# Sixteen-head attention: the causal mask of the late queries' row maximum moved from TensorE to VectorE, and the norm of a later sequence moved within VectorE's order

## The chip, the core and the metric

The kernel is one program on one core of a Trainium2 chip. A core has a matrix engine (TensorE, PE in the profile, with its weight loads shown as PEld), a vector engine (VectorE, DVE), a scalar engine (ScalarE, ACT), GpSimd (POOL) and an engine that issues transfers (SyncE, SP). They run their own instruction streams and meet through semaphores. Matrix products land in PSUM; everything else lies in SBUF. The metric is the device time of one execution in microseconds (us), as the median of the runs.

## The reference, cut to what matters

The program computes a whole network of eight stages, each reading and adding to `x`. Two of them use the sixteen-head attention that is changed: the first stage (called a0 here) and the four layers of the third (a1). Both work on 32 sequences of 256 tokens with 128 features, 16 heads of 8.

```
a0:  x = x + where(isnan(out), 0, out),  out = attn(layernorm(x)) @ w_out.T + b_out
     scores = einsum('bhqd,bhkd->bhqk', q * 8**-0.5, k) + causal_bias     # -inf where key > query
a1:  for l in range(4):
         xn = ln(h);  h = h + attn(xn) @ Wo.T + bo;  h = h + ffn(ln(h))
     scores = (einsum('bhqd,bhkd->bhqk', q, k) + rel_shift(einsum('bhqd,ld->bhql', q + u, r))) * 8**-0.5
     scores = where(key > query, NEG, scores)
both: attn = softmax(scores) ; out = einsum('bhqk,bhkd->bhqd', attn, v)
```

## The kernel before, in words

`attention()` serves both stages: a0 with `rel=False`, a1 with `rel=True`, where the relative positions are folded into extra rows of q and k. It is a software pipeline over the 32 sequences, written out by hand. Each engine has its own block and walks through the same steps `n` = -5 to 32 (`fours`: five loop turns of four steps and the rest unrolled). In step `n` the engines work on several sequences at once: the norm of sequence n+5 on VectorE (`ln_stats`, `ln_apply`, L67), the transposes and projections of n+4 on TensorE, the maximum of each score row of n+2 (the *max pass*), its transposition for n+1, scores, exponentials and values of n, and the normalisation and output projection of n-1.

**The max pass.** A softmax needs the maximum of each row of scores. TensorE forms the scores once with queries on the partitions (`maxima`, L562) in 12 *units* a sequence, u = 3 gr + c for four groups `gr` of four heads. With c = 0 a unit holds the first 128 queries of four heads against the first 128 keys; with c = 1 or 2 it holds the last 128 queries of two heads against all 256 keys. A unit fills one of two PSUM banks (`unit[u % 2]`). The last matmul of a unit (L564) adds `maskq`, a large negative number above the diagonal, over the last 128 keys of each head, and signals `unit_pe`. VectorE takes the maximum over keys, negated, into `mx` with one instruction (`reduce`, L362) and signals `red_done`, for which TensorE waits two units later, ahead of refilling the bank. The negated maxima are split into two bf16 parts (`mparts`, L396 and L397), transposed by TensorE (L643), sent through DRAM and put as two more rows into `sq`, so that the second pass over the scores (`scores`, L580 to L591, keys on the partitions) comes out with the maximum subtracted. ScalarE takes the exponential of a group (L468), GpSimd sets what lies above the diagonal to zero for three of four groups (`affine_select`, L306 and L307), and TensorE multiplies by the values (L610, L612) into `pctx`, which is copied to `ctxp`.

**Order on VectorE in a step** (`step`, the VectorE block): unit 0, `mparts`, units 1 and 2, statistics of the norm, units 3 and 4; in a0 the guarded add of sequence n-2 (L369 to L371), in a1 `u1` and `u2` (L413, L415), which read the projection L653; units 5 and 6; `rec` and `cn` (L424, L425), the context divided by its sums; units 7 and 8; `ln_apply` (L67, two instructions, `xn`); units 9 to 11; in a1 the residual add (L439).

**Order on TensorE in a step:** scores(0), transposes of xn, unit 0, values of n-1, units 1 and 2, the projection L635, the transposed maxima (L643), scores(1), unit 3, values(0), unit 4, in a1 L653, unit 5, transposes of `ctxp` (L665), scores(2), unit 6, values(1), unit 7, the value projection, unit 8, transposes of `cn` (L686), scores(3), unit 9, values(2), unit 10, output projection (L698, L701), unit 11. TensorE waits for `c_taken` (after L425) ahead of L686 and for `u_taken` (after L415) ahead of the value projection.

**Beside them on GpSimd:** the selects, the splitting of projections into bf16 parts (L332 the largest step), the reciprocal square root of the norm and, in a0, an addition that clears `guard`. SyncE issues all transfers; `Kept` holds what stays loaded for a stage (`sk`, `vaug`, the masks, `turn` for a1), and `loaded` counts its transfers; TensorE waits for them ahead of its first unit, VectorE in a1 ahead of its first `u1`.

Of the kernel before, what the change touches and what calls it, by code (L numbers as in the profile page):

```python
# [15 lines left out]
P = 128  # L16
# [142 lines left out]
def attention(nc, core, tag, store, eps, w, kept, layer=None, arriving=None, head=None, head_w=None):  # L159
# [16 lines left out]
    with ExitStack() as stack_:  # L176
# [23 lines left out]
        else:  # L200
# [9 lines left out]

        (w_qk, w_out, bo_done, blank, apart, aside, stats_done, rstd_done, xn_done, t_pe, xnT_done, qk_pe, qk_taken, parts_done, sel_done, unit_pe,
         red_done, mp_done, m_pe, mT_done, s_pe, exp_done, v_pe, v_taken, pv_done, ctx_taken, c_pe, c_taken,
         ct_pe, cT_done, op_pe, op_taken) = k.sem(
            "w_qk w_out bo_done blank apart aside stats_done rstd_done xn_done t_pe xnT_done qk_pe qk_taken parts_done sel_done unit_pe "
            "red_done mp_done m_pe mT_done s_pe exp_done v_pe v_taken pv_done ctx_taken c_pe c_taken "
# [14 lines left out]
        with nc.Block() as block:  # L230
# [119 lines left out]
            def _(v):  # L350
# [4 lines left out]
                def reduce(m, par, u):  # L355

                    gr, c = u // 3, u % 3
                    v.wait_ge(unit_pe, m * UNITS + u + 1)
                    src = unit[u % 2][:, :].rearrange("p (h k) -> p h k", k=P if c == 0 else SEQ)
                    at = gr * GH + (0 if c == 0 else 2 * (c - 1))  # L360
                    dst = mx[par][:, 0, at:at + GH] if c == 0 else mx[par][:, 1, at:at + 2]
                    v.tensor_reduce(dst, src, op=ALU.max, axis=AX.X, negate=True).then_inc(red_done, 1)  # L362

# [9 lines left out]
                def step(i, j):  # L373
# [18 lines left out]
                    if is_seq(n + 1):  # L392
                        if is_seq(n):
                            v.wait_ge(m_pe, n + 1)
                        held = mx[(j + 1) % 2]
                        chain.link(v.tensor_copy(mparts[:, :, 0, :], held[:, :, :]))  # L396
                        v.tensor_tensor(mparts[:, :, 1, :], held[:, :, :], mparts[:, :, 0, :],  # L397
                                        op=ALU.subtract).then_inc(mp_done, 1)
                    units(1, 3)
# [4 lines left out]
                    if not rel and is_seq(n - 2):  # L404
                        add_guarded(n - 2)
                    if rel and once(n, -4):
                        v.wait_ge(kept.loaded, kept.loads)
                        v.wait_ge(b12_done, 1)
                    if rel and is_seq(n + 4):
                        v.wait_ge(u_pe, n + 5)  # L410
# [8 lines left out]
                    if is_seq(n - 1):  # L419
                        v.wait_ge(c_pe, n)  # L420
                        if is_seq(n - 2):
# [5 lines left out]
                                        ).then_inc(c_taken, 1)  # L427
                    units(7, 9)
                    if is_seq(n + 5):
                        v.wait_ge(rstd_done, n + 6)  # L430
                        if is_seq(n + 4):
                            v.wait_ge(t_pe, n + 5)
                        ln_apply(v, rows(store, (n + 5) * QT, QT), moments, rstd, xn).then_inc(xn_done, 1)
                    units(9, 12)
                    if rel and is_seq(n - 1):
# [100 lines left out]
            def _(pe):  # L536
# [4 lines left out]
                def step(i, j):  # L541
                    n = i * 4 + j

                    def maxima(u):
# [15 lines left out]
                        for at, h in enumerate(heads):  # L560
                            q = sq[b][0:KM, gr * GH + h, 0:P] if c == 0 else sq[b][0:KM, gr * GH + h, P:SEQ]
                            pe.matmul(bank[:, at * wide:(at + 1) * wide], q, sk[b][0:KM, gr * GH + h, 0:wide],  # L562
                                      start=(at == 0), stop=False)
                        pe.matmul(bank[:, :].rearrange("p (h k) -> p h k", k=wide)[:, :, wide - P:wide], identb,  # L564
                                  maskq[:, :].unsqueeze(1).broadcast_to((P, len(heads), P)), start=False, stop=True
                                  ).then_inc(unit_pe, 1)

# [1997 lines left out]
class Kept:  # L2565


    def __init__(self, nc, stack, tag, rel):
# [5 lines left out]
        self.ones3 = k.sb("ones3", [P, P], BF16)  # L2574
        self.maskq, self.maskk = k.sb("maskq", [P, P], BF16), k.sb("maskk", [P, P], BF16)
        if rel:
            self.turn = k.sb("turn", [P, 2, SEQ])
        self.loaded, self.filled, self.zeroed = k.sem("loaded filled zeroed")
        self.loads = 16 * (11 if rel else 6)

    def load(self, sp, core):
# [6 lines left out]
        for b in range(4):  # L2588
            at = 96 if self.rel else 80
            sp.dma_start(self.sk[b][at:at + 2, :, :], core["ones2"]).then_inc(self.loaded, 16)  # L2590
        sp.dma_start(self.maskq[:, :], core["maskq"]).then_inc(self.loaded, 16)
        sp.dma_start(self.maskk[:, :], core["maskk"]).then_inc(self.loaded, 16)

# [122 lines left out]
def load_core(nc, a, pool):  # L2716
# [5 lines left out]
    core["arriving"] = Arriving(nc, core, a)  # L2722
    for name in ("maskq", "maskk", "ones2", "esel", "turn", "kturn", "tri", "selhm", "sell", "diag", "iota8"):
        core[name] = a[name]
# [3 lines left out]
def constants():  # L2728
    import numpy as np
    c = {}  # L2730
# [21 lines left out]
    c["ones2"] = b16(np.ones((2, HEADS, SEQ), np.float32))  # L2752
    c["diag"] = np.kron(np.eye(GH, dtype=np.float32), np.ones((32, 9), np.float32))
    c["iota8"] = np.arange(8, dtype=np.float32)[None]
    c["tri"] = np.tril(np.ones((8, 8), np.float32), -1).reshape(64)
# [107 lines left out]
```

## Time and profile before

| | |
|---|---|
| time, median of 3 runs (lowest to highest) | 6254.8 us (6252.84 to 6261.8) |
| profiled execution: own time / span from first to last instruction | 6261.56 / 6259.8 us |
| mean granted TensorE clock in it | 0.949 |
| TensorE busy | 5663.6 us (90%) |
| VectorE busy | 4182.8 us (67%) |
| ScalarE busy | 2815.0 us (45%) |
| GpSimd busy | 2135.9 us (34%) |
| instructions | 121332 |

The busy shares are averages over stages that are limited by different things. a0 lies at about 30 to 570 us of the span, the four layers of a1, with their feed-forward parts between them, at about 2010 to 4590 us. For a change in the attention, stretches within these are read, not the whole span.

### The profile page before, as it was taken

The page shows a single profiled execution, that of the slowest core. Times are in us where ns is not written, and L with a number is a line of the kernel's source. Part 1 is how long each engine was busy: PE and PEld are TensorE (multiplying, and loading weights), DVE is VectorE, ACT ScalarE, POOL GpSimd, SP SyncE. Part 2 cuts the span into 40 slices and gives each one's busy share as a digit, 9 for nine tenths or more (in the row PEclk, how much of TensorE's full clock was granted, in tenths as well). Part 3 has the DMA queues.
Part 4 walks back from the last instruction along what each step waited for, and adds up shares of the span by engine and source line. Part 5 has one row for each costly group of instructions (what it writes and reads, how often), then busy time and mean ns, then how long its engine had stood idle before and what let it go on. Part 6 is the DMA issues. An engine that isn't in the chain of part 4 may idle for free. (4 is left out here: it accounts for less than half of the span.)

```text
span 6259.8 us, 121332 instructions
## 1 busy us (share of the span) xinstructions
PE 5663.6 (90%) x38029; PEld 3508.3 (56%) x38029; DVE 4182.8 (67%) x9572; ACT 2815.0 (45%) x4608; POOL 2135.9 (34%) x3000
## 2 busy tenths in 40 slices
PE   7997999999997899879997999889988989886677
PEld 5664444444443677457754776467754556634464
DVE  6875666666665788358854886378835656578764
ACT  4553222222222455535553555445554645533344
POOL 5661000000000666146632665166610012253312
PEclk9998999999998999989998999999998999987799
DMA  4332222222223656046622564066600000000002
GB/s 133 103 106 98 97 96 98 95 96 98 99 94 89 165 155 160 9 121 158 157 63 68 155 160 116 7 165 157 157 13 5 0 7 0 1 4 0 0 2 62
DMA packets 526329, 527.02 MB, mean 84 GB/s; under 512 B 55699, under 2 KB 436706, under 8 KB 503781
## 3 DMA queue, kind: packets, MB, share of 16 engines
q1 hardware_dynamic: 517684, 517.90, 29.7%
q10 hardware_dynamic: 8320, 5.25, 0.4%
q8 instruction: 148, 2.42, 0.2%
q14 instruction: 177, 1.44, 0.1%
HBM read 337.88 MB, written 185.07 MB: 84 GB/s over the span
## 5 line engine op out<-in xcount | busy, mean ns | idle before, releaser
L362 DVE TENSOR_REDUCE a_mx<-a_unit 128x2 f32<-128x512 f32 (+1 forms) x1920 | 1288.2, 686 | 411.8 <-PE a_unit L564 405.5
L468 ACT ACTIVATE a_prob<-a_slot 128x1536 f32<-128x1536 f32 x640 | 928.5, 1451 | 643.3 <-PE a_slot L587 503.4
L562 PE MATMUL a_unit<-a_sk,a_sq 96*128 96x256 bf16 (+3 forms) x5120 | 746.0, 250 | 75.8 <-DMA a_sk<-a_kscratch 41.2
L1177 ACT ACTIVATE f_silu<-f_pG 128x512 f32<-128x512 f32 x528 | 314.8, 598 | 935.0 <-PE f_pG L1252 921.0
L564 PE MATMUL a_unit<-a_maskq,identb 128*128 128x256 bf16 (+1 forms) x1920 | 602.1, 314 | 0.0
L1119 DVE TENSOR_TENSOR f_gated<-f_spread,f_silu 128x512 f32<-128x512 f32 x512 | 354.5, 692 | 351.1 <-ACT f_silu L1177 307.0
L1229 PE MATMUL f_pO<-f_hidden,f_wd 128*128 128x512 f32 x1056 | 545.7, 598 | 13.8 <-DVE f_hidden L1121 13.3
L1252 PE MATMUL f_pG<-f_xnT,f_wg 128*128 128x512 f32 x1056 | 541.1, 594 | 0.0
L1256 PE MATMUL f_pU<-f_xnT,f_wu 128*128 128x512 f32 x1056 | 540.2, 593 | 0.0
L562 PEld LDWEIGHTS a_unit<-a_sk,a_sq 96*128 96x128 bf16 (+1 forms) x5120 | 384.2, 99 | 277.2 <-DVE a_mx L362 154.2
L306 POOL TENSOR_SCALAR_AFFINE_SELECT a_prob<-a_prob 128x512 f32<-128x512 f32 x480 | 309.5, 645 | 578.0 <-ACT a_prob L468 561.4
L610 PE MATMUL a_pctx<-a_prob,a_vaug 128*32 128x256 f32 x5120 | 422.0, 391 | 22.1 <-POOL a_prob L307 21.0
L580 PE MATMUL a_slot<-a_sq,a_sk 98*128 98x256 bf16 (+1 forms) x2560 | 405.3, 273 | 6.5 <-ACT a_prob L468 6.2
L60 POOL TENSOR_SCALAR f_veps<-f_moments 128x2 f32<-128x2 f32 (+1 forms) x48 | 10.6, 222 | 1104.1 <-DVE f_moments L1006 1018.7
L1121 DVE TENSOR_TENSOR f_hidden<-f_pU,f_gated 128x512 f32<-128x512 f32 x512 | 354.2, 692 | 40.5 <-issue 3.0
L1229 PEld LDWEIGHTS f_pO<-f_hidden,f_wd 128*128 128x128 f32 x1056 | 194.4, 189 | 287.2 <-issue 187.3
L1256 PEld LDWEIGHTS f_pU<-f_xnT,f_wu 128*128 128x128 f32 x1056 | 200.9, 190 | 253.1 <-issue 245.7
L1252 PEld LDWEIGHTS f_pG<-f_xnT,f_wg 128*128 128x128 f32 x1056 | 196.4, 191 | 224.1 <-issue 224.1
L307 POOL TENSOR_SCALAR_AFFINE_SELECT a_prob<-a_prob 128x512 f32<-128x512 f32 x480 | 309.2, 644 | 0.0
L839 ACT ACTIVATE f_act_out<-f_pH,f1h_b 128x512 f32<-128x512 f32 x256 | 175.9, 687 | 232.1 <-PE f_pH L865 230.3
L865 PE MATMUL f_pH<-f_xnT,f1h_w 128*128 128x512 f32 x512 | 267.8, 608 | 3.8 <-ACT f_xnT L830 3.8
L612 PE MATMUL a_pctx<-a_prob,a_vaug 128*32 128x128 f32 x5120 | 270.1, 273 | 0.0
(409 smaller groups left out, 11173.0 us busy)
## 6 DMA issues: line engine op xcount, KB each, us to landing
f_spread<-f_scratch SPq DMA_DIRECT2D x1024, 128.0 KB, 2.9
a_sq<-a_qscratch SPq DMA_DIRECT2D x128, 768.0 KB, 5.8
a_sk<-a_kscratch SPq DMA_DIRECT2D x160, 384.0 KB, 6.6
a_qscratch<-a_parts SPq DMA_DIRECT2D x288, 192.0 KB, 2.3
a_qscratch<-a_parts SPq DMA_DIRECT2D x288, 128.0 KB, 2.2
a_kscratch<-a_parts SPq DMA_DIRECT2D x160, 192.0 KB, 2.4
a_kscratch<-a_parts SPq DMA_DIRECT2D x160, 128.0 KB, 2.2
a_qscratch<-a_parts SPq DMA_DIRECT2D x288, 64.0 KB, 1.8
```

The lines of the kernel that those rows point to most:

```text
L362: v.tensor_reduce(dst, src, op=ALU.max, axis=AX.X, negate=True).then_inc(red_done, 1)
L468: act.activation(prob[gr % 2][:, :], slot[:, :], ACT.Exp, scale=SCALE).then_inc(exp_done, 1)
L562: pe.matmul(bank[:, at * wide:(at + 1) * wide], q, sk[b][0:KM, gr * GH + h, 0:wide], start=(at == 0), stop=False)
L564: pe.matmul(bank[:, :].rearrange("p (h k) -> p h k", k=wide)[:, :, wide - P:wide], identb, maskq[:, :].unsqueeze(1).broadcast_to((P, len(h ...
L580: pe.matmul(slot[:, h * SEQ:(h + 1) * SEQ], sk[b][0:KS, gr * GH + h, 0:P], sq[b][0:KS, gr * GH + h, :], start=(h % 2 == 0), stop=(gr < SEL ...
L610: pe.matmul(out, va[:, 0, gr * GH + h, :], pb[:, h * SEQ:(h + 1) * SEQ], start=(gr % 2 == 0), stop=False)
L1119: chain.link(v.tensor_tensor(gated[:, :], spread[c % RING][:, :], silu[c % 2][:, :], op=ALU.mult))
L1121: v.tensor_tensor(hidden[c % 2][:, :], pU[c % 2][:, :], gated[:, :], op=ALU.mult).then_inc(hidden_done, 1)
L1177: act.activation(silu[c % 2][:, :], pG[c % 2][:, :], ACT.Silu).then_inc(silu_done, 1)
L1229: ins = pe.matmul(pO[:, :], wd[:, c, :], hidden[c % 2][:, :], start=(c == 0), stop=(c == NC - 1))
L1252: pe.matmul(pG[c % 2][:, :], wg[:, c * P:(c + 1) * P], xnT[b][:, :], start=True, stop=True).then_inc(g_pe, 1)
L1256: pe.matmul(pU[c % 2][:, :], wu[:, c * P:(c + 1) * P], xnT[b][:, :], start=True, stop=True).then_inc(u_pe, 1)
```

## The change

The late units (c = 1 and 2) lose their mask matmul. VectorE adds the mask while it takes the maximum: for each of the unit's two heads one `tensor_tensor_reduce` adds `late` (128 x 256, f32: zeros over the first 128 keys, the large negative number above the diagonal over the last 128) to the scores, writes the sum back into the same PSUM bank, and leaves the maximum of the row in `mx`. Each builds into two instructions, the pass and a one-element read of the accumulated maximum. The wait for TensorE stands on a semaphore increment of VectorE ahead of the two. The early units (c = 0) keep their mask matmul and their reduce. The maxima are no longer negated; the two instructions that form `mparts` multiply by -1 instead. `ln_apply` moves from behind unit 8 to behind unit 4 (in a0 behind the guarded add), ahead of `u1` and `u2`. `late` is loaded once for a0 and once for a1, in front of `maskk`, and `loads` grows by one; VectorE waits for the loads in a0 too, once, at step -2.

```diff
-                    dst = mx[par][:, 0, at:at + GH] if c == 0 else mx[par][:, 1, at:at + 2]
-                    v.tensor_reduce(dst, src, op=ALU.max, axis=AX.X, negate=True).then_inc(red_done, 1)
+                    if c == 0:
+                        v.tensor_reduce(mx[par][:, 0, at:at + GH], src, op=ALU.max, axis=AX.X).then_inc(red_done, 1)
+                    else:
+                        v.sem_inc(unit_seen, 1)
+                        for h in range(2):
+                            ins = v.tensor_tensor_reduce(src[:, h, :], src[:, h, :], kept.late[:, :], 1.0, NEG, ALU.add,
+                                                         ALU.max, mx[par][:, 1, at + h:at + h + 1])
+                        ins.then_inc(red_done, 1)
...
-                        chain.link(v.tensor_copy(mparts[:, :, 0, :], held[:, :, :]))
-                        v.tensor_tensor(mparts[:, :, 1, :], held[:, :, :], mparts[:, :, 0, :],
-                                        op=ALU.subtract).then_inc(mp_done, 1)
+                        chain.link(v.tensor_scalar(mparts[:, :, 0, :], held[:, :, :], -1.0, None, ALU.mult))
+                        v.scalar_tensor_tensor(out=mparts[:, :, 1, :], in0=held[:, :, :], scalar=-1.0,
+                                               in1=mparts[:, :, 0, :], op0=ALU.mult, op1=ALU.subtract).then_inc(mp_done, 1)
...
                     units(3, 5)
                     if not rel and is_seq(n - 2):
                         add_guarded(n - 2)
+                    if is_seq(n + 5):
+                        v.wait_ge(rstd_done, n + 6)
+                        if is_seq(n + 4):
+                            v.wait_ge(t_pe, n + 5)
+                        ln_apply(v, rows(store, (n + 5) * QT, QT), moments, rstd, xn).then_inc(xn_done, 1)
...
+                    if not rel and once(n, -2):
+                        v.wait_ge(kept.loaded, kept.loads)
...
-                    units(7, 9)
-                    if is_seq(n + 5):
-                        ...
-                        ln_apply(v, rows(store, (n + 5) * QT, QT), moments, rstd, xn).then_inc(xn_done, 1)
-                    units(9, 12)
+                    units(7, 12)
...
-                            pe.matmul(bank[:, at * wide:(at + 1) * wide], q, sk[b][0:KM, gr * GH + h, 0:wide],
-                                      start=(at == 0), stop=False)
-                        pe.matmul(bank[:, :].rearrange("p (h k) -> p h k", k=wide)[:, :, wide - P:wide], identb,
-                                  maskq[:, :].unsqueeze(1).broadcast_to((P, len(heads), P)), start=False, stop=True
-                                  ).then_inc(unit_pe, 1)
+                            ins = pe.matmul(bank[:, at * wide:(at + 1) * wide], q, sk[b][0:KM, gr * GH + h, 0:wide],
+                                            start=(at == 0), stop=(c > 0 and at == 1))
+                        if c == 0:
+                            ins = pe.matmul(bank[:, :].rearrange("p (h k) -> p h k", k=P), identb,
+                                            maskq[:, :].unsqueeze(1).broadcast_to((P, GH, P)), start=False, stop=True)
+                        ins.then_inc(unit_pe, 1)
...
+        sp.dma_start(self.late[:, :], core["late"]).then_inc(self.loaded, 16)
```

VectorE before, in the loop of a1, from unit 5 on (L362 is the maximum of one unit, L424 and L425 are `rec` and `cn`, L67 is the norm):

```order
L358 REGISTER_ALU
L362 TENSOR_REDUCE a_mx<-a_unit 128x2
L358 REGISTER_ALU
L362 TENSOR_REDUCE a_mx<-a_unit 128x4
L424 RECIPROCAL a_rec<-a_ring 128x32
L425 TENSOR_TENSOR a_cn<-a_ring,a_rec 128x256
L358 REGISTER_ALU
L362 TENSOR_REDUCE a_mx<-a_unit 128x2
L358 REGISTER_ALU
L362 TENSOR_REDUCE a_mx<-a_unit 128x2
L430 REGISTER_ALU
L67 TENSOR_SCALAR a_xn<-h_store,a_moments,a_rstd 128x128 x2
```

The norm stands behind units 7 and 8, and so behind `cn`. VectorE now, in the same loop, from the second head of unit 4 to unit 5 (L366 is the pass over one head and the read of its maximum; L426 and L428 are `u1` and `u2`, L413 and L415 before):

```order
L366 ISA a_unit,a_mx<-a_unit,a_late 128x256
L366 ISA a_mx 128x1
L413 REGISTER_ALU
L67 TENSOR_SCALAR a_xn<-h_store,a_moments,a_rstd 128x128 x2
L426 SCALAR_TENSOR_TENSOR a_u<-a_ring,a_b12s,a_turn 128x256
L428 SCALAR_TENSOR_TENSOR a_u<-a_ring,a_b12s,a_turn 128x256
L358 REGISTER_ALU
L366 ISA a_unit,a_mx<-a_unit,a_late 128x256
L366 ISA a_mx 128x1
L366 ISA a_unit,a_mx<-a_unit,a_late 128x256
L366 ISA a_mx 128x1
```

A late unit is four instructions, and the norm stands between unit 4 and `u1`, ahead of `cn`. TensorE before, in the loop of a1, units 4 and 5 with L653 between them:

```order
L556 REGISTER_ALU
L562 MATMUL a_unit<-a_sk,a_sq 128x256 x2
L564 MATMUL a_unit<-a_maskq,identb 128x2x128
L653 MATMUL a_ring<-a_xnT,a_u 128x256 x2
L556 REGISTER_ALU
L562 MATMUL a_unit<-a_sk,a_sq 128x256 x2
L564 MATMUL a_unit<-a_maskq,identb 128x2x128
L665 MATMUL a_ring<-ident,a_ctxp 128x128 x4
```

The same place on TensorE now:

```order
L563 REGISTER_ALU
L569 MATMUL a_unit<-a_sk,a_sq 128x256 x2
L661 MATMUL a_ring<-a_xnT,a_u 128x256 x2
L563 REGISTER_ALU
L569 MATMUL a_unit<-a_sk,a_sq 128x256 x2
L673 MATMUL a_ring<-ident,a_ctxp 128x128 x4
```

Only the two mask matmuls are gone; nothing on TensorE changes its place.

## Rows read from the trace of the kernel before

**Rows 1.** Costliest groups: engine, operation, shapes, count; busy, mean ns; idle ahead, releaser.

```profile
L362 DVE TENSOR_REDUCE a_mx<-a_unit 128x2 f32<-128x512 f32 (+1 forms) x1920 | 1288.2, 686 | 411.8 <-PE a_unit L564 405.5
```

**Rows 2.** Groups by shape, TensorE: the mask matmul of the late units.

```profile
L564 PE MATMUL a_unit<-a_maskq,identb 128*128 128x256 bf16 x1280 | 354.6, 277 | 0.0
```

**Rows 3.** a0, a1: length, busy (count) of PE PEld DVE ACT POOL; clock; DMA.

```profile
100.00:500.00 400.00, 385.24 (x4381) 278.95 (x4379) 317.46 (x647) 235.79 (x340) 236.85 (x336) 1.00 0.38 105
2150.00:2490.00 340.00, 340.00 (x3802) 254.34 (x3800) 280.26 (x557) 195.62 (x269) 228.19 (x290) 1.00 0.61 158
```

**Rows 4.** Timeline of TensorE in a1: start, length, instruction.

```profile
2289.87 0.27 PE L564 MATMUL a_unit<-a_maskq,identb 128*128 128x256 bf16 x1
...
2291.07 0.27 PE L564 MATMUL a_unit<-a_maskq,identb 128*128 128x256 bf16 x1
2291.18 0.60 PE L665 MATMUL a_ring<-ident,a_ctxp 128*128 128x128 f32 x4
...
2294.74 0.38 PE L686 MATMUL a_ring<-ident,a_cn 128*128 128x128 f32 x2
...
2304.83 0.39 PE L562 MATMUL a_unit<-a_sk,a_sq 96*128 96x256 bf16 x2
2305.06 0.27 PE L564 MATMUL a_unit<-a_maskq,identb 128*128 128x256 bf16 x1
```

**Rows 5.** Timeline of VectorE in a1, idle time and releaser in brackets.

```profile
2290.18 0.69 DVE L362 TENSOR_REDUCE a_mx<-a_unit 128x2 f32<-128x512 f32 x1 [0.55 <-PE a_unit L564]
2291.05 0.48 DVE L413 SCALAR_TENSOR_TENSOR a_u<-a_ring,a_b12s,a_turn 128x256 f32<-128x256 f32 x1 [0.18 <-PE a_ring L653]
2291.45 0.48 DVE L415 SCALAR_TENSOR_TENSOR a_u<-a_ring,a_b12s,a_turn 128x256 f32<-128x256 f32 x1
2291.84 0.68 DVE L362 TENSOR_REDUCE a_mx<-a_unit 128x2 f32<-128x512 f32 x1
2292.92 0.69 DVE L362 TENSOR_REDUCE a_mx<-a_unit 128x4 f32<-128x512 f32 x1 [0.40 <-PE a_unit L564]
2293.53 0.35 DVE L424 RECIPROCAL a_rec<-a_ring 128x32 f32<-128x32 f32 x1
2293.95 0.42 DVE L425 TENSOR_TENSOR a_cn<-a_ring,a_rec 128x256 f32<-128x256 f32 x1
...
2295.55 1.94 DVE L67 TENSOR_SCALAR a_xn<-h_store,a_moments,a_rstd 128x128 f32 x2
```

**Rows 6.** Waits of the weight loads in a0, 100 to 500: total, times, longest.

```profile
PEld a_ring L686 <- DVE a_cn L425: 10.1, 26, 0.7
```

**Rows 7.** Timeline of VectorE in a0: the guarded add.

```profile
307.47 0.41 DVE L369 TENSOR_TENSOR a_isnum<-a_osb 128x256 int32<-128x256 f32 x1
...
309.35 1.27 DVE L362 TENSOR_REDUCE a_mx<-a_unit 128x2 f32<-128x512 f32 x2
```

**Rows 8.** Timeline of VectorE and GpSimd in a1: norms beside GpSimd's work.

```profile
2295.50 1.65 POOL L332 TENSOR_TENSOR a_rest<-a_f32s,a_parts 128x768 f32<-128x768 f32 x1
...
3517.04 0.63 POOL L307 TENSOR_SCALAR_AFFINE_SELECT a_prob<-a_prob 128x512 f32<-128x512 f32 x1
...
3517.54 0.34 DVE L67 TENSOR_SCALAR a_xn<-h_store,a_moments,a_rstd 128x128 f32 x1
```

**Rows 9.** Timeline of ScalarE in the last attention: an accumulator read.

```profile
5974.51 0.37 ACT L2222 ACTIVATE a_prob<-a_pS,a_negm 128x128 f32<-128x128 f32 x1
5974.78 0.19 ACT L2222 ACTIVATION_READ_ACCUMULATOR a_prob<-a_pS,a_negm 128x1 f32 x1
5974.87 0.47 ACT L2222 ACTIVATE a_prob<-a_pS,a_negm 128x256 f32<-128x256 f32 x1
```

**Rows 10.** Groups by shape, VectorE: 256 elements from PSUM.

```profile
L439 DVE TENSOR_TENSOR h_store<-a_ring,h_store 128x256 f32 x80 | 33.1, 414 | 0.0
L2171 DVE TENSOR_REDUCE a_mx<-a_pS 128x1 f32<-128x256 f32 x32 | 13.3, 414 | 0.0
```

**Rows 11.** DMA issues: queue, count, size, median us to landing.

```profile
a_kscratch<-a_parts SPq DMA_DIRECT2D x160, 128.0 KB, 2.2
```

More of the change, by code:

```diff
@@ L209, in attention @@
         ring = [k.ps(f"ring{b}", [P, BLK]) for b in range(2)]
-        (w_qk, w_out, bo_done, blank, apart, aside, stats_done, rstd_done, xn_done, t_pe, xnT_done, qk_pe, qk_taken, parts_done, sel_done, unit_pe,
+        (w_qk, w_out, bo_done, blank, apart, aside, stats_done, rstd_done, xn_done, t_pe, xnT_done, qk_pe, qk_taken, parts_done, sel_done, unit_pe, unit_seen,
          red_done, mp_done, m_pe, mT_done, s_pe, exp_done, v_pe, v_taken, pv_done, ctx_taken, c_pe, c_taken,
          ct_pe, cT_done, op_pe, op_taken) = k.sem(
-            "w_qk w_out bo_done blank apart aside stats_done rstd_done xn_done t_pe xnT_done qk_pe qk_taken parts_done sel_done unit_pe "
+            "w_qk w_out bo_done blank apart aside stats_done rstd_done xn_done t_pe xnT_done qk_pe qk_taken parts_done sel_done unit_pe unit_seen "
             "red_done mp_done m_pe mT_done s_pe exp_done v_pe v_taken pv_done ctx_taken c_pe c_taken "
@@ L427, in step @@
                                         ).then_inc(c_taken, 1)
-                    units(7, 9)
-                    if is_seq(n + 5):
-                        v.wait_ge(rstd_done, n + 6)
-                        if is_seq(n + 4):
-                            v.wait_ge(t_pe, n + 5)
-                        ln_apply(v, rows(store, (n + 5) * QT, QT), moments, rstd, xn).then_inc(xn_done, 1)
-                    units(9, 12)
+                    units(7, 12)
                     if rel and is_seq(n - 1):
@@ L2575, in __init__ @@
         self.maskq, self.maskk = k.sb("maskq", [P, P], BF16), k.sb("maskk", [P, P], BF16)
+        self.late = k.sb("late", [P, SEQ])
         if rel:
@@ L2578, in __init__ @@
         self.loaded, self.filled, self.zeroed = k.sem("loaded filled zeroed")
-        self.loads = 16 * (11 if rel else 6)
+        self.loads = 16 * (12 if rel else 7)
     def load(self, sp, core):
@@ L2722, in load_core @@
     core["arriving"] = Arriving(nc, core, a)
-    for name in ("maskq", "maskk", "ones2", "esel", "turn", "kturn", "tri", "selhm", "sell", "diag", "iota8"):
+    for name in ("maskq", "maskk", "ones2", "esel", "turn", "kturn", "tri", "selhm", "sell", "diag", "iota8", "late"):
         core[name] = a[name]
@@ L2753, in constants @@
     c["diag"] = np.kron(np.eye(GH, dtype=np.float32), np.ones((32, 9), np.float32))
+    c["late"] = np.concatenate([np.zeros((P, P), np.float32), above], 1)
     c["iota8"] = np.arange(8, dtype=np.float32)[None]
```

## The prediction

> **What bounds the kernel now.** The change touches only the sixteen-head attention: one pass in a0 and four in a1, each over 32 sequences. The grouped rows name the scene: the max pass (L362) is VectorE's largest group, and most of its idle time ended with TensorE's mask matmul L564 [rows 1]. Then I read two steady stretches by engine. In a1 TensorE is busy for 340.00 of 340.00 us at a granted clock of 1.00, VectorE for 280.26; in a0 TensorE is busy for 385.24 of 400 [rows 3]. So TensorE sets the pace of a1, where no matmul of that stretch waits, and in a0 something else takes part. The order of time gives the period: the mask of unit 4 starts at 2289.87 and, one sequence later, at 2305.06, so 15.19 us a sequence [rows 4]; 160 sequences of that are some 2430 us, over a third of the run. In a0 the weight load of L686 waits for VectorE's L425 26 times in 400 us, 10.1 us in all [rows 6]: there VectorE's way from unit 4 to L425 closes the loop already.
>
> I call the eight units with c > 0 of each sequence late units, the other four early ones.
>
> **What is taken from TensorE.** 1280 mask matmuls [rows 2]. Their 277 ns is the life of one; what one costs the stream is the step to the next matmul, 2291.07 to 2291.18, 0.11 us [rows 4]. Eight a sequence: 0.88 us, so TensorE alone could run a1 in 15.19 - 0.88 = 14.31 us. 160 sequences bring 141 us at the very most.
>
> **What VectorE gets.** A late unit was one TENSOR_REDUCE: 0.69 us long, 0.61 from its start to the next one's where nothing waits (2292.92 to 2293.53) [rows 5]. It becomes two pairs: a 256-element pass over scores and mask, which also writes the sums back into PSUM, and a one-element instruction that brings out the maximum. Let p be what one pair holds VectorE. The trace shows neither half. For the pass, the nearest rows are L439 (two sources, one in PSUM, 256 elements, 414 ns) [rows 10] and L413 with L415, which are 0.48 long but start 0.40 apart [rows 5]: successive instructions overlap by 0.08, so 0.33 to 0.40. For the second half the only kin is ScalarE's accumulator read, 0.19 long, with the next instruction 0.09 behind its start [rows 9]. I take 0.35 + 0.09: **p = 0.44**. Below: the 256 elements themselves cost 686 - 414 = 272 ns, from the reduces of 512 and of 256 elements [rows 1, 10], so p is not under 0.27; I hold 0.33 for the low end, L439 with a free second half. Above: if writing into the bank that is being read made the pass as dear as a 512-element one, 0.61, with ScalarE's 0.20 behind it, 0.81; nothing excludes it, but it is far from the rows of like shape.
>
> **The norm.** L67's two instructions took 1.94 us at 2295.55 [rows 5], since GpSimd's L332, which reads two operands in SBUF, ran from 2295.50 for 1.65 [rows 8]. In its new place, behind unit 4, GpSimd has its causal selects at most. Beside such a select (L307, from 3517.04 for 0.63) one L67 started at 3517.54 and took 0.34 [rows 8]: not held up. So two cost 0.34 + 0.34 less the 0.08 overlap, twice counted towards the next start: 0.52. But it now stands ahead of u1 and u2, unit 5 and L425, which TensorE waits for.
> The Trainium skill ("SBUF — State Buffer", Who interferes with whom) says that a two-port VectorE instruction and GpSimd exclude each other, the second to issue being blocked to the end of the first. L332 agrees with it, the 0.34 beside L307 does not; by the rule the norm would lose up to a select's length, which is a rival below.
>
> **The new loop in a1.** From unit 4 being ready, VectorE runs: 0.09 for the start (0.04 as now, from the mask's end at 2290.14 to 2290.18 [rows 4, 5], and 0.05, an estimate between nothing and ScalarE's one-element step of 0.09, for the semaphore step that now holds the wait), 2p for unit 4, 0.52 for the norm, 0.79 for L413 and L415 (2291.05 to 2291.84), 2p for unit 5, 0.61 for unit 6, 0.42 to L425 and 0.43 for it [rows 5]: 2.86 + 4p to L686. TensorE then goes from L686 at 2294.74 to the next unit 4 at 2304.83 [rows 4], 10.09 us, of which the masks of units 10, 11, 1 and 2 go (0.44), and unit 4's own two matmuls take 0.11 to the second's start and 0.27 to its end: 10.03. The sum is 12.89 + 4p. Before, the same chain had spare time, so L686 waited for nothing. At p = 0.44 it is 14.65 us, over TensorE's 14.31. VectorE's whole load must fit too: 280.26/340 of 15.19 is 12.52 us, less eight reduces (5.52), less the norm's contention (1.94 - 0.60 = 1.34), plus eight late starts of 0.09, so 6.4 + 16p: 13.4 at 0.44, below 14.65. It crosses 15.19 at p = 0.55.
> So a1 gains 0.54 a sequence. Of each pass's 30 steps with both scores and max pass I count 27 as steady: 4 x 27 x 0.54 = **-58 us**.
>
> **The other terms.** In a0 the same chain binds before, with the guarded add L369 to L371 in it (1.88 us, 307.47 to 309.35) [rows 7]. It grows by two late units (4p - 1.22), the norm 0.52, the late start 0.05, and loses five masks (0.55): 4p - 1.20 = 0.56 us, times 27, **+15 us**. In the two steps ahead of each pass, with max passes and no scores, VectorE leads: 16p - 8 x 0.61 less the 1.34 of the norm, 0.8 us, ten such steps, **+8 us**. L396 and L397 become two instructions of the same size, L402 and L403, behind unit 0, where nothing waits tightly: nothing; if they are 0.05 dearer, that is VectorE's idle time. One more load of 128 KB stands on SyncE's queue at the start of a0 and of a1; loads of that size land 2.2 us from issue [rows 11], behind maskq's, and TensorE's first unit waited for that group already: under 1 us each, taken as nothing. The granted clock stays at 1.00: in a0 it did, with TensorE's short waits [rows 3].
> Sum: -58 + 15 + 8 = -35, from the profiled execution's own 6261.6 us to 6226.6. That execution lies 6.8 above the median of the runs, so the median should be **6220 us**.
>
> **The rivals.**
> *VectorE becomes the bound (22%).* Each pair ends before the next begins. At p = 0.61 (0.41 + 0.20, both at full length) VectorE needs 6.4 + 9.8 = 16.2 us in a1, +1.0 x 108; in a0, which has the add (1.88) for u1 and u2 (0.79), 17.3, +2.1 x 27; in the lead-in +3.5 x 10: +200 us, 6455. It decides from p = 0.55 in a1. For it: the second half needs the first one's last element, and the trace has no such pair on this engine; against it, ScalarE's read starts 0.10 before its ACTIVATE ends and the rows of L413 and L415 overlap. The Trainium skill ("VectorE: DVE Perf Modes", The DRAIN you can't avoid) speaks for it: the next operation does not start until the pipe is empty. By that rule the pair costs its full durations and this rival is the forecast; the 0.40 between two starts of 0.48 long instructions here does not bear it out.
> *Gain and loss cancel (17%).* At p = 0.50, a1 runs at 14.89 (-32 us), a0 loses 0.80 x 27 (+22), the lead-in 1.8 x 10 (+18): +8, 6262. For it: p is an estimate, and 0.06 more on it is enough.
> *The norm is blocked in its new place (6%).* A select's 0.63 on the chain of a1: 15.28, no longer a gain; +10 + 15 + 8, 6288. Then the move beside GpSimd does not do what it says.
> *A cheap pair (7%).* At p = 0.33 a1 runs at TensorE's floor: -0.88 x 108 = -95, a0 +3, lead-in -10: 6155.
>
> **The numbers.** The forecast has 48%, its own range from p = 0.38 (about 6190) to 0.48 (about 6245). The range of 6160 to 6440 leaves out most of the cheap case and the upper part of the first rival, under 2 in 10. A run of this kernel can be told from no change by 0.2%, 12.5 us. Faster by more: 45 of the forecast's 48, 7 and 2 of the cancelling case, 0.54. Within: 3 + 11 + 1, 0.15. Slower: 22 + 4 + 5, 0.31.
>
> **What would show it.** In the steady stretch of a1: matmuls L572 only for early units; a period of 14.5 to 14.8; pairs whose starts lie 0.4 to 0.48 apart; L67 at 0.34 each beside L306 or L307; TensorE waiting at the transposes of a_cn for VectorE, and nowhere else for more than a few tenths. In a0 the period grows to about 15.7. If VectorE is busy all through and TensorE waits ahead of each late unit, the pair is dear and I am wrong by the first rival; if L67 is 0.9 long, by the third.

## The result and the profile after

The changed kernel takes 6408.24 us (median, 6407.32 to 6409.51) against 6258.3 of the kernel before beside it: 1.0239 times, 95% interval 1.0221 to 1.0257. I had forecast 6220, faster; it is slower by 150 us. The profiled execution has a span of 6406.3 us, 146.5 more than before. Where they come from can be read from when each stage begins on TensorE: the routed experts after a0 begin 49.2 us later (619.9 against 570.7), the stage after a1 150.4 later (4884.8 against 4734.4). So a0 lost 49 us and a1 about 100; nothing was lost elsewhere.

A table of VectorE's step lengths (from one start of L369, in a0, or of L413, in a1, to the next) shows how. *Inner* are the steps of a1 within a turn of the four-step loop, *end* the one that holds the loop's branch. The kernels tried below stand beside; every number is from their traces, times are medians, beside runs of before with medians of 6258 to 6265. The steps come from one profiled execution of each kernel.

| kernel | time, us | ratio (95%) | a0 step | a1 inner | a1 end |
|---|---|---|---|---|---|
| before | 6258.3 | | 15.22 | 15.18 | 15.30 |
| after | 6408.2 | 1.0239 (1.0221, 1.0257) | 17.15 | 15.47 | 19.55 |
| norm alone | 6286.9 | 1.0037 (1.0023, 1.0051) | 15.99 | 15.21 | 15.22 |
| masks alone | 6319.3 | 1.0085 (1.0069, 1.0102) | 15.53 | 14.91 | 18.60 |
| after, 90 drains | 6353.7 | 1.0147 (1.0129, 1.0164) | 16.96 | 15.48 | 15.53 |
| after, 40 drains | 6409.9 | 1.0226 (1.0209, 1.0243) | 17.82 | 15.52 | 18.13 |
| masks alone, 90 drains | 6266.2 | 1.0007 (0.9998, 1.0017) | 15.55 | 14.98 | 15.52 |
| the same, norm behind unit 9 | 6239.9 | 0.9967 (0.9954, 0.9979) | 15.57 | 14.78 | 14.64 |
| the same, masks moved in a1 only | 6229.3 | 0.9946 (0.9929, 0.9963) | 15.19 | 14.78 | 14.74 |
| before, norm behind unit 9 | 6268.4 | 1.0013 (1.0003, 1.0023) | 15.24 | 15.17 | 15.28 |

The windows of the changed kernel answer to [rows 3] (the columns are those there):

```profile
100.00:500.00 400.00, 347.52 (x3691) 243.81 (x3692) 314.49 (x1145) 209.13 (x305) 209.79 (x301) 0.94 0.34 95
2200.00:2540.00 340.00, 315.01 (x3371) 222.40 (x3369) 269.87 (x1026) 182.62 (x251) 213.18 (x272) 0.97 0.56 147
```

TensorE is no longer the pace: it was busy for all of a stretch of a1 and now idles for 25 of 340 us, and in a0 for 52 of 400, where it idled for 15 before. VectorE is not full either (270 of 340). The granted clock has fallen below 1.00 in both stretches; before, it was 1.00 in both. In a1 the fall lies behind the ends of the turns: 0.87 from 2263 to 2276, and 1.00 from 2160 to 2263. The groups by shape answer the question that the prediction turned on, what a pair costs:

```profile
L366 DVE CUSTOM_DVE_ANT_0 a_unit<-a_unit,a_late 128x256 f32<-128x256 f32 x2560 | 1016.5, 451 | 195.4 <-PE a_unit L569 187.6
L366 DVE DVE_READ_ACCUMULATOR2_ANT a_mx<- 128x1 f32 x2560 | 360.1, 141 | 0.0
```

A pass is 451 ns and a read 141 ns. That would be 0.59 for a pair if they followed one another, but they don't. The timeline of VectorE in a1, from unit 4 to the division that TensorE waits for:

```profile
2304.01 0.43 DVE L366 CUSTOM_DVE_ANT_0 a_unit<-a_unit,a_late 128x256 f32<-128x256 f32 x1 [0.59 <-PE a_unit L569]
2304.36 0.14 DVE L366 DVE_READ_ACCUMULATOR2_ANT a_mx<- 128x1 f32 x1
2304.36 0.47 DVE L366 CUSTOM_DVE_ANT_0 a_unit<-a_unit,a_late 128x256 f32<-128x256 f32 x1
2304.75 0.14 DVE L366 DVE_READ_ACCUMULATOR2_ANT a_mx<- 128x1 f32 x1
2304.75 1.28 DVE L67 TENSOR_SCALAR a_xn<-h_store,a_moments,a_rstd 128x128 f32 x2
2305.94 0.47 DVE L426 SCALAR_TENSOR_TENSOR a_u<-a_ring,a_b12s,a_turn 128x256 f32<-128x256 f32 x1
2306.34 0.47 DVE L428 SCALAR_TENSOR_TENSOR a_u<-a_ring,a_b12s,a_turn 128x256 f32<-128x256 f32 x1
2306.73 0.41 DVE L366 CUSTOM_DVE_ANT_0 a_unit<-a_unit,a_late 128x256 f32<-128x256 f32 x1
...
2308.47 0.42 DVE L438 TENSOR_TENSOR a_cn<-a_ring,a_rec 128x256 f32<-128x256 f32 x1
```

The read starts with the next pass, at the same 2304.36: it costs nothing, and the next instruction starts 0.34 to 0.39 behind the start of a pass, 0.37 on average over these four. So p is 0.37, better than the 0.44 of the forecast, and the pairs are not the loss. The norm is: 1.28 us, and 1.19 to the next instruction's start, where 0.52 was expected. GpSimd, in the same stretch:

```profile
2304.71 0.64 POOL L306 TENSOR_SCALAR_AFFINE_SELECT a_prob<-a_prob 128x512 f32<-128x512 f32 x1 [0.73 <-ACT a_prob L475]
2305.31 0.63 POOL L307 TENSOR_SCALAR_AFFINE_SELECT a_prob<-a_prob 128x512 f32<-128x512 f32 x1
```

A select began 0.04 before the norm; the first half of the norm lasts to 2305.44, as the first select (2305.35) ends, the second to 2306.02, as the second select (2305.94) ends. TensorE pays: unit 7 waits 0.38 until unit 5 is taken, and then L694, the transposes of `cn`, waits another 0.25 in such a step.

```profile
2307.64 0.39 PE L569 MATMUL a_unit<-a_sk,a_sq 96*128 96x256 bf16 x2 [0.38 <-DVE a_mx L366]
...
2308.95 0.44 PE L694 MATMUL a_ring<-ident,a_cn 128*128 128x128 f32 x2 [0.25 <-DVE a_cn L438]
```

The other loss of a1 stands at the end of each turn. VectorE's first instruction there, and TensorE behind it:

```profile
2267.14 0.69 DVE L362 TENSOR_REDUCE a_mx<-a_unit 128x4 f32<-128x512 f32 x1 [3.31 <-issue]
```

```profile
2267.88 0.61 PE L569 MATMUL a_unit<-a_sk,a_sq 96*128 96x256 bf16 x2 [2.94 <-DVE a_mx L362]
```

"issue" means that VectorE waited for nothing that the profile shows. Its records stop behind the branch of the loop for 3.4 to 3.7 us at the branches back in the first layer, and it idles 3.3 to 3.6 us at all 16 of a1; in the kernel before the gap was 0.25. The page's rows on DMA queues name what moved in that time; of before and of after:

```profile
q14 instruction: 177, 1.44, 0.1%
```

```profile
q14 instruction: 279, 2.29, 0.1%
```

102 more packets of instructions, nearly all of 8 KB. Placed against VectorE's instructions, five of them come in every turn of a1: two in the gap, when no instruction of the turn has run, and three after about 6, 72 and 205 of the turn's 329. In before, whose turn has 201 instructions, none comes within a turn.

In a0 there is no such gap. There the norm and the guarded add stand on TensorE's path together:

```profile
317.64 0.86 DVE L375 TENSOR_TENSOR a_isnum<-a_osb 128x256 int32<-128x256 f32 x1
318.57 0.72 DVE L376 COPY_PREDICATED a_guard<-a_isnum,a_osb 128x256 f32<-128x256 int32 x1
319.47 0.55 DVE L377 TENSOR_TENSOR x_store<-a_guard,x_store 128x256 f32 x1 [0.18 <-issue]
319.94 1.38 DVE L67 TENSOR_SCALAR a_xn<-x_store,a_moments,a_rstd 128x128 f32 x2
```

```profile
322.16 0.61 PE L569 MATMUL a_unit<-a_sk,a_sq 80*128 80x256 bf16 x2 [2.23 <-DVE a_mx L366]
```

L375 takes 0.86 in place of 0.41 [rows 7] and the norm 1.38; TensorE, which needs unit 5 taken before it can fill unit 7, idles 2.23 us, and comes back slowly: its two matmuls take 0.61 where 0.39 is usual. The window in which TensorE resumes (columns as in [rows 3]):

```profile
322.00:326.00 4.00, 3.84 (x22) 3.15 (x23) 2.99 (x13) 0.92 (x3) 2.70 (x4) 0.57 0.15 42
```

A granted clock of 0.57 is almost the lower level, 1.2 GHz, throughout. Such a wait does not always bring it: behind a wait of 2.23 us that ends at 340.1 the clock is 1.00. That makes it possible to compare whole steps of the same kernel with the same work and the same longest wait, 1.44 us:

```profile
165.80:181.90 16.10, 14.03 (x160) 9.85 (x159) 13.17 (x50) 8.97 (x13) 9.01 (x14) 1.00 0.24 66
384.60:402.30 17.70, 15.62 (x160) 10.59 (x159) 13.19 (x50) 8.97 (x13) 8.99 (x14) 0.90 0.32 91
```

VectorE is busy for the same time in both, TensorE for 1.6 us more at the lower clock. So of a0's 25 steady steps 11 have the full clock and take 16.0 to 16.1 us (longest wait 0.98 or 1.44) or 16.8 to 16.9 (2.23), 16.26 on average; the other 14, with waits of 1.44 to 2.24 and a granted clock of 0.82 to 0.91, take 17.2 to 19.2.

### The profile page after: what moved, and what is told of

Its sections match the earlier page's. It is cut to its first block and busy times, and to the rows that moved or that the text cites. A ratio compares the mean times of both kernels' runs of the same rounds, so it can differ in the third digit from the quotient of the medians.

```text
span 6406.3 us, 123899 instructions
## 1 busy us (share of the span) xinstructions
PE 5639.0 (88%) x36749; PEld 3410.7 (53%) x36749; DVE 4279.6 (67%) x13412; ACT 2815.8 (44%) x4608; POOL 2130.7 (33%) x3000
## 5 line engine op out<-in xcount | busy, mean ns | idle before, releaser
L366 DVE CUSTOM_DVE_ANT_0 a_unit<-a_unit,a_late 128x256 f32<-128x256 f32 x2560 | 1016.5, 451 | 195.4 <-PE a_unit L569 187.6
L362 DVE TENSOR_REDUCE a_mx<-a_unit 128x4 f32<-128x512 f32 x640 | 439.2, 686 | 292.9 <-PE a_unit L572 232.9
L1237 PE MATMUL f_pO<-f_hidden,f_wd 128*128 128x512 f32 x1056 | 546.1, 599 | 14.3 <-DVE f_hidden L1129 14.0
L588 PE MATMUL a_slot<-a_sq,a_sk 98*128 98x256 bf16 (+1 forms) x2560 | 420.5, 280 | 8.9 <-ACT a_prob L475 6.6
L60 POOL TENSOR_SCALAR f_veps<-f_moments 128x2 f32<-128x2 f32 (+1 forms) x48 | 10.6, 222 | 1105.8 <-DVE f_moments L1014 1020.2
L366 DVE DVE_READ_ACCUMULATOR2_ANT a_mx<- 128x1 f32 x2560 | 360.1, 141 | 0.0
L588 PEld LDWEIGHTS a_slot<-a_sq,a_sk 98*128 98x128 bf16 (+1 forms) x2560 | 238.3, 99 | 65.0 <-ACT a_prob L475 18.4
```

Of the source, the lines that this page charges most:

```text
L362: v.tensor_reduce(mx[par][:, 0, at:at + GH], src, op=ALU.max, axis=AX.X).then_inc(red_done, 1)
L366: ins = v.tensor_tensor_reduce(src[:, h, :], src[:, h, :], kept.late[:, :], 1.0, NEG, ALU.add, ALU.max, mx[par][:, 1, at + h:at + h + 1])
L588: pe.matmul(slot[:, h * SEQ:(h + 1) * SEQ], sk[b][0:KS, gr * GH + h, 0:P], sq[b][0:KS, gr * GH + h, :], start=(h % 2 == 0), stop=(gr < SEL ...
L1237: ins = pe.matmul(pO[:, :], wd[:, c, :], hidden[c % 2][:, :], start=(c == 0), stop=(c == NC - 1))
```

## The experiments

Three theories stood against one another. A: the norm in its new place is held by GpSimd's selects and lengthens the chain that TensorE waits for. B: VectorE's loop of a1, 201 instructions before and 329 now, is not kept between turns, and its start is fetched anew at each branch. C: the pairs are too dear.

**Norm alone.** The kernel before with only this edit:

```
                     units(3, 5)
                     ...
+                    if is_seq(n + 5):
+                        ...
+                        ln_apply(v, rows(store, (n + 5) * QT, QT), moments, rstd, xn).then_inc(xn_done, 1)
-                    units(7, 9)
-                    if is_seq(n + 5):
-                        ...
-                        ln_apply(v, rows(store, (n + 5) * QT, QT), moments, rstd, xn).then_inc(xn_done, 1)
-                    units(9, 12)
+                    units(7, 12)
```

> The kernel before with the norm alone moved behind unit 4; the masks stay on TensorE and VectorE's loops keep their 201 and 210 instructions. Theory A (the norm in its new place is held by GpSimd's selects and lengthens the chain to TensorE's transposes of cn): L67's pair about 1.28 us in a1 as in the changed kernel, the chain 15.3 us a sequence against TensorE's 15.19, +10 us in a1; in a0, where the chain bound already, +0.5 to +1.3 a sequence, +14 to +35: 6280 to 6305 us. Theory B (the loss is the fetch of VectorE's longer loop at each turn): no stall after the branch, time within 10 us of before, 6258. Theory C (the pairs are too dear): no change, 6258.

Measured: 6286.9, 1.0037 times before. a0's step is 15.99, +0.77; a1's hardly moves, where theory A had +10 us. The norm takes 0.93 there, since a select holds one of its halves and not both, and the chain fits beside the masks on TensorE. A is shown for a0; in a1 the norm is harmless as long as a late unit is one reduce.

```profile
100.00:500.00 400.00, 367.44 (x4166) 265.94 (x4158) 299.19 (x623) 225.16 (x327) 228.87 (x325) 1.00 0.36 102
2200.00:2500.00 300.00, 299.92 (x3362) 224.42 (x3354) 228.22 (x496) 173.23 (x240) 203.43 (x258) 1.00 0.61 159
```

TensorE idles 33 of 400 us in a0 and not at all in a1, at the full clock.

**Masks alone.** The changed kernel with the norm back behind unit 8 (`units(7, 9)`, `ln_apply`, `units(9, 12)`).

> The changed kernel with the norm back behind unit 8. VectorE's loop in a1 keeps its 329 instructions and its place in the program. Theory A alone: the whole loss goes, TensorE's 0.88 a sequence comes back: about 6160 us. Theory B alone: the stall of 3.4 to 3.7 us stays at all 16 loop ends of a1, with a granted clock below 1.00 behind it (about 4.5 us each, 72 in all), and nothing else changes: 6400. Both: a1 steps of 14.3 to 14.5 with loop ends of 18 to 19, a0 back to 15.2 or a little under: 6220 to 6250. Theory C: a1 steps stay near 15.4, 6390 or more.

Measured: 6319.3, slower than before by 0.85%, and than I expected from both theories together. The end steps are 18.60, so the stall stays without the norm's move, and B holds:

```profile
DVE a_mx L362 <- issue: 13.3, 4, 3.5
```

(VectorE's waits in a1, 2200 to 2500: four of up to 3.5 us.) But the inner steps fell to 14.91 alone, not to 14.3.

**After, 90 drains.** 90 empty instructions of VectorE, once, while GpSimd fills a1's constants:

```
             @block.gpsimd
             def _(g):
                 kept.fill(g)
+
+            @block.vector
+            def _(v):
+                for _ in range(90):
+                    v.drain()
```

> The changed kernel with 90 empty drain instructions of VectorE once ahead of a1's layers (2 more for the block), so that a1's loop begins 92 instructions later in VectorE's program. Theory B (the loop of 329 instructions lies across the blocks in which instructions are fetched, such that its start has been given up when the loop branches back): no instruction fetch inside the loop of a1 any more, gap after the branch from 3.4 to about 0.3 us, loop-end steps from 19.5 to 15.5; 16 x 4.5 = 72 us less, about 6336. Theory A or C: 6408, as the changed kernel, plus at most 5 us for the drains.

Measured: 6353.7, 54.5 us less than the changed kernel by the medians, where 72 were expected. End steps are 15.53, the instruction packets fall to 200, by 79, which is nearly 16 turns of five. The same loop, with the same 329 instructions, is kept when it begins 92 instructions later. Theory B is shown. A and C say nothing of it.

**After, 40 drains.** The same with `range(40)`.

> The changed kernel with 40 drains ahead of a1's layers in place of 90 (42 instructions with the block's own two). If the stall hangs on where a1's loop lies, and not on drains being there: the loop's start moves from about 66 to about 24 instructions ahead of a border, and its end from about 7 to about 49 behind the third one, so it still spans four blocks. The gap of 3.4 us behind each turn's branch stays, the fetches inside a turn come at about 30 and 163 instructions in place of 72 and 205, and the time is that of the changed kernel, 6400 to 6412. If the drains themselves (or the wait they bring) take the stall away: 6354, as with 90.

Measured: 6409.9, within the interval of the changed kernel, and 282 packets. The fetches inside a turn of the first layer moved to about 33 to 52, 166 and 290 of 329 instructions, with two more at 2 and 8; I had named 30 and 163, and not the one at 290. The stall is there but smaller, 2.1 to 2.3 us, and end steps are 18.13:

```profile
2278.13 0.69 DVE L362 TENSOR_REDUCE a_mx<-a_unit 128x4 f32<-128x512 f32 x1 [2.30 <-issue]
```

So drains as such take nothing away; the place does. The shorter stall did not show in the time. Its profiled execution, the slowest of four, had a slower a0 (17.82 a step), though the code of a0 is the same: 19 of 25 steps have a clock under 1.00, against 14 in the changed kernel and 10 with 90 drains, while the steps at the full clock average 16.1 to 16.3 in all three. So a0's step in one profile is uncertain by some tenths, and how much of the stall's relief a0 took in the other executions is not shown.

**Masks alone, 90 drains.** Both edits.

> Norm back behind unit 8 and the 90 drains ahead of a1's layers: the mask's move alone, without the fetch stall. By the sum of the prediction with the pair at the 0.383 us that the trace shows: chain in a1 12.89 - 0.52 + 4 x 0.383 = 13.9, under TensorE's floor of 14.31, so a step of 14.3 to 14.4: -0.8 x 108 = -86; a0 -0.19 x 27 = -5: 6160 to 6170 us. Theory A alone: the same as the run without the shift. Theory C: 6350 or more.

Measured: 6266.2, no change against before, and 100 us above what I expected. The stall is gone (53 us less than without the drains), and still the 95 us that TensorE was freed of are not won. Theory A as the only cause of the rest is refuted: something else holds a1 at 14.98. The window and VectorE's norm in it:

```profile
2300.00:2360.00 60.00, 58.63 (x649) 41.76 (x648) 54.94 (x197) 34.88 (x49) 41.16 (x52) 1.00 0.60 158
```

```profile
2305.65 1.90 DVE L67 TENSOR_SCALAR a_xn<-h_store,a_moments,a_rstd 128x128 f32 x2
```

VectorE is busy for 54.9 of 60 us, and the largest part of TensorE's waits between 2200 and 2500 is for its reduces:

```profile
PE a_unit L570 <- DVE a_mx L362: 3.9, 18, 0.4
```

In its old place the norm is held by GpSimd's L332, as in before [rows 5, 8]; the 1.94 us cost nothing there as long as VectorE had time.

**Norm behind unit 9**, where GpSimd is at the end of L332 and goes on to a cast (L333):

```
-                    units(7, 9)
+                    units(7, 10)
...
-                    units(9, 12)
+                    units(10, 12)
```

> All late masks on VectorE, no fetch stall (the 90 drains), and the norm behind unit 9 instead of behind unit 8. Theory D (with the norm behind unit 8, VectorE itself is the bound of a1 at 14.9 us a sequence, since L67 takes 1.9 us beside GpSimd's L332): behind unit 9 GpSimd is past L332, the norm takes 0.6, VectorE's sequence falls to 13.6 and TensorE's floor of 14.31 sets the pace: a1 steps 14.3 to 14.5, 0.5 x 108 = 55 to 65 us under the same kernel with the norm behind unit 8 (6266), 6195 to 6215. Rival E (a1 is held at 14.9 by the waits for unit banks, whatever the norm costs): 6260 to 6270.

Measured: 6239.9, faster than before by 0.33%, and 26 us under the kernel with the norm behind unit 8, not 55 to 65. The norm is short now in 13 of the 19 sequences between 2200 and 2500:

```profile
2215.04 0.59 DVE L67 TENSOR_SCALAR a_xn<-h_store,a_moments,a_rstd 128x128 f32 x2
```

In the other six its second half takes 0.90 to 0.98, to 0.08 behind the end of the cast L333. Inner steps are 14.78, end steps 14.64. Theory D, VectorE as the bound, has the sign and half the size, and rival E, with no gain, is refuted; TensorE's floor of 14.31 is not reached. TensorE's rows of this run tell where the remaining 0.4 stands. Averaged over the inner steps, its time from the mask matmuls to the next ones falls from 2.11 us a step to 1.24, as the masks should give, but its time from the transposes of `xn` to unit 0 grows from 0.25 to 0.72. Unit 0 waits there for the load of the keys (before, and now, 2200 to 2500):

```profile
PE a_unit L562 <- DMA a_sk<-a_kscratch: 0.3, 1, 0.3
```

```profile
PE a_unit L570 <- DMA a_sk<-a_kscratch: 5.7, 10, 1.1
```

The norm's place alone does not make the load late: the control below, with the norm behind unit 9 and steps of 15.17, has no such wait. Whether the shorter step does it alone, or only together with the norm's place, no run separates.

**Masks moved in a1 only**, a0 as before:

```
-                    if c == 0:
+                    if c == 0 or not rel:
...
-                                            start=(at == 0), stop=(c > 0 and at == 1))
-                        if c == 0:
+                                            start=(at == 0), stop=(rel and c > 0 and at == 1))
+                        if c == 0 or not rel:
```

> The same, but a0 keeps its late masks on TensorE and one reduce for each late unit; only a1 has the masks on VectorE. a0 had 15.5 us a sequence with the masks on VectorE and 15.2 before: theory D gives about 0.3 x 27 = 8 us less than the run with all masks on VectorE, 6190 to 6205. Rival E: 6250 to 6262.

Measured: 6229.3, 0.9946 times before: the fastest of all, 32 us above the middle of the expectation. Its wait for the keys' load is the same (6.0 us from 2200 to 2500). a0 is back at 15.19 a step, and the 10.6 us against the run before agree with the 8 expected.

**Before, norm behind unit 9**, the control.

> The kernel before with the norm alone moved behind unit 9, masks on TensorE: a control for the two runs with masks on VectorE. In a1 TensorE is saturated, so nothing changes there; in a0 the norm leaves no chain it was in. All theories: within 10 us of before, 6250 to 6265. If it is faster by more, the gain of the other two is the norm's and not the masks'.

Measured: 6268.4, 1.0013 (1.0003, 1.0023): within 10 us of the before beside it, 3 us above the range. The norm's place alone gains nothing: without the masks' move there is no gain of the last two.

**Twelve more drains in a0** (on the kernel with masks alone and 90 drains, `for _ in range(12): v.drain()` at VectorE's start).

> The mask's move alone with the 90 drains ahead of a1, and 12 more drains once at VectorE's start in a0. Theory B (fetch): the instruction fetches of the changed kernel in a1 come at 0, 0, 6, 72 and 205 instructions into a turn, so that blocks are 128 instructions and the loop's end lies a few instructions behind a third block border; the loop of a0, 17 instructions earlier in its block and 9 longer, ends within 6 instructions of one. 12 instructions push it over: a gap of 3.4 us behind the branch and five 8 KB fetches in each of a0's four turns, a0 longer by 4 x 2 to 4.5 us; a1 unchanged and without a stall. Without theory B: no stall in a0, since 338 instructions were kept there before.

Measured, in a single run: 6251.3, no fetch in a0's turns, no gap, 200 packets, steps of 15.53 in a0. The stall that theory B was to bring did not come: a miss. From the packets of a1 I had reckoned that a0's loop lies within 6 instructions of the same border, by counting instructions between the two stages; that is not so. What decides whether a loop of 330 instructions is kept I can't say for a place that I have not run.

## Why the prediction was wrong, step by step

- *What bounds the kernel, and what is taken from TensorE:* right. The mask's step was 0.11 us at all eight places of a step, and the rows behind the masks shrink by 0.87 a step once the masks are gone. What of it shows in the step is less: 15.19 to 14.78 with the norm behind unit 9, where the keys' load takes 0.47 back. The 0.88 in full was not reached in any kernel.
- *The pair:* right in kind, and on the safe side in size: 0.37 against the 0.44 taken. The row of L413 and L415 [rows 5] had it; ScalarE's 0.09 for its accumulator read [rows 9] has no counterpart on VectorE. The first rival, which I thought likeliest after the forecast, is refuted as a price, though VectorE did become the bound of a1 once the norm stood beside L332 (14.98). The Trainium skill ("VectorE: DVE Perf Modes", The DRAIN you can't avoid) says that the next operation waits for an empty pipe, and adds, which the prediction left out, that one that is not held starts earlier. The records agree with the addition: passes of 0.43 and 0.47 start 0.35 to 0.39 apart.
- *The norm:* the step that failed first. I read "not held up" from one L67 beside a select [rows 8]. But that select ran from 3517.04 for 0.63, to 3517.67, and L67 began at 3517.54: 0.13 us of overlap. A held norm ends 0.08 behind the select, so an overlap under 0.26 can't be told from none in an instruction of 0.34. In a1 of the changed kernel, between 2200 and 2540, the 36 halves of the norms that met both selects took 671 ns on average, and the four that met no work of GpSimd 343. The rule that I set aside, of the Trainium skill ("SBUF — State Buffer", Who interferes with whom), that the second to issue waits for the first, was the right one: the trace agrees, with both halves ending 0.08 behind a select. The third rival had its mechanism, but it priced one select, and in a1 alone; it was two, 1.19 us from the norm's start to the next instruction, and 0.67 over what I took.
- *The loop of a1:* the chain measures, from unit 4's last matmul (2303.82) to L694 (2308.95), 5.13 us where 2.86 + 4 x 0.44 = 4.62 was forecast: +0.67 for the norm, -0.30 for the pairs, +0.10 for the start (0.19, not 0.09), and +0.04 in small steps. The rest of the round is 10.32, not 10.03: TensorE has short waits elsewhere too. Together 15.45 a step, in place of 14.65. Putting the norm back behind unit 8 takes 0.50 of it away (15.48 to 14.98, both with 90 drains).
- *What no step had:* the loop's length. I added 128 instructions to each turn of VectorE and priced them one by one, but not their fetch. The runs give it: 54.5 us with the norm moved (58 if each is set against the before beside it), 53.1 with it in its old place, over a third of the loss. The Trainium skill ("Runtime: NRT & Kernel Launch", Instruction fetch mechanics) says that a taken branch whose target lies outside what is held costs a fetch; the stall of 3.4 us at 329 instructions and none at 201 agrees. The Trainium skill gives in the same section a size for what is held, two blocks of 256 instructions; by it 329 could lie in two blocks or in three, as the loop is placed. No run here shows the blocks. What the runs do show is that the size of the loop alone doesn't decide: the same 329 instructions stall in one place and not in another. The trace of before could have warned: the experts' loop, 613 VectorE instructions a turn, has gaps of 3.2 to 3.4 us behind all of its six branches back.
- *a0:* forecast +0.56 a step, measured +1.93. Norm alone gives +0.77 and masks alone +0.31 (15.53), 1.08 together, and that is what the steps at the full clock show: 16.26, +1.04. The other 0.9 is the 14 steps of 25 with a granted clock under 1.00, a term that the prediction put at nothing. I had taken 1.00 from a trace whose waits were all under 0.8. That the clock makes the difference, and not the longer waits alone, is read from steps with the same wait at either clock; no run was made to try it by itself.
- *The lead-in and the load of `late`:* small, and not separated by any run.

The sum in the terms of the runs, each against the before beside it: +25 for the norm alone, +4 for the masks alone without the fetch, +53 to +58 for the fetch; some 85 of 150. The other 65 are what norm and masks do to each other, and the step table says where, within some us. In a1 the inner step is +0.03 with the norm alone, -0.20 with the masks alone and +0.30 with both (with 90 drains), so 0.47 more than their sum, over some 27 x 4 steps 51 us. In a0 it is 1.93 against 0.77 + 0.31, 0.85 more, over 25 steps 21 us, and there it is the clock. In a1 the chain over `cn` has room for either of them, not for both.

## What to carry to other kernels

Work moved to an engine with idle time is not free there: look at what waits for each instruction behind the new one, and at the length of a loop's body on that engine, since a longer turn can cost a fetch of its first instructions (3.4 us here, for 128 more, in one place of the program and not in another). Whether two engines hold each other up is not read from one short overlap; take rows in which the overlap is longer than the instruction itself, and compare the mean with and without. A relief of the bounding engine is worth what the second engine leaves of it: here 31 us of 95, and that only after the norm was put at the end of the long GpSimd instruction that had held it; the next limit, a load, stood close behind.

## What the runs showed of the hardware

- VectorE's read of an accumulated maximum (141 ns) starts together with the next pass, and costs no time; two passes of 256 elements over PSUM and SBUF, written back into PSUM, start 0.34 to 0.39 us apart.
- A TENSOR_TENSOR with both operands in SBUF (L375) and a TENSOR_SCALAR over SBUF (L67) were held to the end of GpSimd's affine selects that had begun before them (0.86 against 0.41, 0.67 against 0.34). It goes the other way round too: in the five steps of a0 where L375 began 0.03 to 0.05 ahead of the select, it took 0.42, and the select 0.88 to 0.89 in place of 0.64. The passes of L366, with one operand in PSUM, were not held: in the changed kernel, between 100 and 2540 us, 191 that began with over 0.2 us of a select still to run took 455 ns on average, 222 beside no work of GpSimd 453.
- 92 instructions executed once, ahead of a loop, took 54.5 us off 6408; 42 in the same place took off nothing.
- The same step of a0, with the same longest wait of 1.44 us, took 16.1 us at a granted clock of 1.00 and 17.7 at 0.90.
